# Weight transfers between x and h stores, low halves and row weights exchanged between two engines, another layout of the one-hot tile

## The edit

SyncE loads the large up, large down and small down weights in 8 parts, 4 of them ahead of the first h store and two after each of the first two; h is stored once for each group of four blocks. The run of dummy matmuls before the tiles goes from 60 to 20. All low halves are made by VectorE, 4 before the tiles and one in each tile; the products that give a mixed tile's row weights and indices move from VectorE to GpSimd. tile_hot has its four slots innermost. In the routing stage the logits come before the row transposes, ScalarE does the last group's exponentials before its copies, the chosen probabilities and ranks are made ahead of the placing, and the last group's weights ahead of all tile_hot.

```diff
-    KEEP, KEEP_BEFORE_ROWS, KEEP_BEFORE_TILES = 4, 40, 60
+    KEEP, KEEP_BEFORE_ROWS, KEEP_BEFORE_TILES = 4, 40, 20
...
-            tile_hot = sb_late("tile_hot", [P, RING, TOP_K, TILES], F16)
+            tile_hot = sb_late("tile_hot", [P, RING, TILES, TOP_K], F16)
...
-            def store_h(b):
-                sp.wait_ge(rows_copied, b + 1)
-                sp.wait_ge(weights_put, 2 * (b // UNROLL + 1))
-                sp.dma_start(h_dram[b * P:(b + 1) * P, :], h_sb[:, b % H_RING, :]).then_inc(h_stored[b // UNROLL], 16)
...
+            def load_weights(n):
+                e = slice(n * EXPERTS // WEIGHT_PARTS, (n + 1) * EXPERTS // WEIGHT_PARTS)
+                sp.dma_start(w_large_up[:, e], large_up[:, e]).then_inc(weights_loaded, 16)
+                sp.dma_start(w_large_down[:, e], large_down[:, e]).then_inc(weights_loaded, 16)
+                c = slice(n * CHUNKS // WEIGHT_PARTS, (n + 1) * CHUNKS // WEIGHT_PARTS)
+                sp.dma_start(w_small_down[:, c], small_down[:, c]).then_inc(small_down_loaded, 16)
+            def store_h(g):
+                sp.wait_ge(rows_copied, UNROLL * (g + 1))
+                sp.wait_ge(weights_put, 2 * (g + 1))
+                half = g % 2 * UNROLL
+                rows = h_dram[g * UNROLL * P:(g + 1) * UNROLL * P, :].rearrange("(u p) d -> p u d", p=P)
+                sp.dma_start(rows, h_sb[:, half:half + UNROLL, :]).then_inc(h_stored[g], 16)
             sp.dma_start(w_small_up[:, :, :, :], small_up).then_inc(small_up_loaded, 16)
...
-            for g in range(GROUPS):
-                for j in range(UNROLL):
-                    load_weights(g * UNROLL + j)
-                for j in range(UNROLL):
-                    store_h(g * UNROLL + j)
-            sp.dma_start(w_large_down[:, :, :], large_down).then_inc(weights_loaded, 16)
+            for n in range(WEIGHT_PARTS // 2):
+                load_weights(n)
+            for g in range(GROUPS):
+                store_h(g)
+                for n in range(WEIGHT_PARTS // 2 + 2 * g, min(WEIGHT_PARTS // 2 + 2 * g + 2, WEIGHT_PARTS)):
+                    load_weights(n)
...
-            def make_low(c):
-                pool.wait_ge(w_high_made, c + 1)
-                pool.tensor_tensor(w_low[:, c], w_small_up[:, c], w_high[:, c].bitcast(F32), ALU.subtract)\
-                    .then_inc(low_by_pool, 1)
+            def weigh_mixed(t):
+                j, row = t % UNROLL, h_tile[:, t % H_RING, :]
+                pool.wait_ge(gathered[t % H_RING], 16 * (t // H_RING + 1))
+                if t >= UNROLL:
+                    pool.wait_ge(hidden_ready, t - UNROLL + 1)
+                    pool.wait_ge(scattered[j], 16 * (t // UNROLL))
+                pool.tensor_tensor(mixed_weight[:, j, 0:2], row[:, D + 2 * t:D + 2 * t + 2], rows_of[:, t, :], ALU.mult)
+                index = D + EXPERTS + 2 * t
+                pool.tensor_tensor(mixed_index[:, j, :], row[:, index:index + 2], index_of[:, t, :], ALU.mult)\
+                    .then_inc(mixed_step, 1)
+                pool.wait_ge(mixed_step, t + 1)
+                pool.tensor_scalar(scatter_index[:, j:j + 1], mixed_index[:, j, 0:1], mixed_index[:, j, 1:2], None, ALU.add)
+                pool.tensor_tensor(mixed_weight[:, j, 2:3], mixed_weight[:, j, 0:1], mixed_weight[:, j, 1:2], ALU.add)\
+                    .then_inc(mixed_weighed, 1)
...
             for t in range(H_AHEAD):
                 gather(t)
+            pool.wait_ge(masks_ready, 1)
+            weigh_mixed(0)
+            weigh_mixed(1)
             for t in range(TILES):
-                if VECTOR_LOWS + t < CHUNKS:
-                    make_low(VECTOR_LOWS + t)
...
+                if t + 2 < MIXED:
+                    weigh_mixed(t + 2)
...
+                if g + 1 < GROUPS:
+                    copy_rows(g)
+                    exponents(g)
+                else:
+                    exponents(g)
+                    copy_rows(g)
...
                 route(g)
+                pick(g)
                 place(g)
                 if g + 1 < GROUPS:
                     weigh(g)
...
                 dve.tensor_tensor(tile_hot[:, b % RING, :, :],
-                                  iota_half[:, 0:TILES].unsqueeze(1).broadcast_to([P, TOP_K, TILES]),
-                                  slot_tile[:, b, :].unsqueeze(2).broadcast_to([P, TOP_K, TILES]), ALU.is_equal)\
+                                  iota_tile[:, :, :],
+                                  slot_tile[:, b, :].unsqueeze(1).broadcast_to([P, TILES, TOP_K]), ALU.is_equal)\
                     .then_inc(tile_hots, 1)
-            for b in range(2 * RING):
-                make_tile_hot(b)
             weigh(GROUPS - 1)
-            for b in range(2 * RING, BLOCKS):
+            for b in range(BLOCKS):
                 make_tile_hot(b)
...
                 if t < MIXED:
-                    weigh_mixed(t)
+                    dve.wait_ge(mixed_weighed, t + 1)
...
                 if t + 1 < TILES:
                     multiply(t + 1)
+                if LOWS_BEFORE + t < CHUNKS:
+                    make_low(LOWS_BEFORE + t)
...
-            def finish_group(g, first=False):
+            def finish_group(g):
                 pe.wait_ge(hT_copied, KC * (g + 1))
+                if g:
+                    pe.wait_ge(shifted_ready, g)
                 for j in range(UNROLL):
...
                     for c in range(KC):
                         last = pe.matmul(bank[5][:, j * EXPERTS:(j + 1) * EXPERTS], hT[:, c, j, :],
                                          w_gate[:, c, :], start=c == 0, stop=c == KC - 1)
                 last.then_inc(logits_ready, 1)
+                for b in range(g * UNROLL, (g + 1) * UNROLL):
+                    if b >= 2:
+                        pe.wait_ge(rows_copied, b - 1)
+                    for c in range(KC):
+                        last = pe.transpose(bank[3 + b % 2][:, c * P:(c + 1) * P], hT[:, c, b % UNROLL, :], identity[:, :])
+                    last.then_inc(rows_ready, 1)
...
-                    last = pe.matmul(table, row_hot[:, b, k, :], tile_hot[:, b % RING, k, :], start=False, stop=False)
+                    last = pe.matmul(table, row_hot[:, b, k, :], tile_hot[:, b % RING, :, k], start=False, stop=False)
```

More of the change, by code:

```diff
@@ L57, in moe_kernel @@
     SPLIT_FIRST = CHUNKS * 5 // 8
-    VECTOR_LOWS = 4
+    LOWS_BEFORE = 4
     POOL_HOTS = TOP_K - 1
@@ L71, in moe_kernel @@
     FILLER, TAKEN = -1.0, -2.0
-    BLOCK_EXPERTS, BLOCK_CHUNKS = EXPERTS // BLOCKS, CHUNKS // BLOCKS
+    WEIGHT_PARTS = 8
     ROUTE_STEPS = 8
-    KEEP, KEEP_BEFORE_ROWS, KEEP_BEFORE_TILES = 4, 40, 60
-    WEIGH_STEPS = 3
+    KEEP, KEEP_BEFORE_ROWS, KEEP_BEFORE_TILES = 4, 40, 20
+    WEIGH_STEPS = 2
     PLACE_STEPS = 5
@@ L148, in moe_kernel @@
             iota_half = sb_late("iota_half", [P, P], F16)
+            iota_tile = sb_late("iota_tile", [P, TILES, TOP_K], F16)
             probs = sb_late("probs", [P, UNROLL, EXPERTS])
@@ L201, in moe_kernel @@
         index_of = sb("index_of", [P, CHUNKS, 2])
-        mixed_weight = sb("mixed_weight", [P, 2, 3])
-        mixed_index = sb("mixed_index", [P, 2, 2])
+        mixed_weight = sb("mixed_weight", [P, UNROLL, 3])
+        mixed_index = sb("mixed_index", [P, UNROLL, 2])
         scatter_index = sb("scatter_index", [P, UNROLL], I32)
@@ L228, in moe_kernel @@
         mixed_step = sem("mixed_step")
-        mixed_indexed = sem("mixed_indexed")
+        mixed_weighed = sem("mixed_weighed")
         squared = sem("squared")
@@ L234, in moe_kernel @@
         w_high_made = sem("w_high_made")
-        low_by_pool = sem("low_by_pool")
         low_by_vector = sem("low_by_vector")
@@ L319, in _ @@
                 sp.dma_start(rows[:, D + EXPERTS:], spare_index[:, v, :]).then_inc(spare_rows_stored, 16)
-            sp.dma_start(w_small_up[:, :, :, :], small_up).then_inc(small_up_loaded, 16)
-            def store_h(b):
-                sp.wait_ge(rows_copied, b + 1)
-                sp.wait_ge(weights_put, 2 * (b // UNROLL + 1))
-                sp.dma_start(h_dram[b * P:(b + 1) * P, :], h_sb[:, b % H_RING, :]).then_inc(h_stored[b // UNROLL], 16)
[L329 to L334, removed]
@@ L390, in _ @@
             iota(iota_half[:, :], [[1, P]], 0, 0).then_inc(iotas_made, 1)
+            iota(iota_tile[:, :, :], [[1, TILES], [0, TOP_K]], 0, 0).then_inc(iotas_made, 1)
             iota(token_value[:, :], [[P, BLOCKS]], 1, 1).then_inc(iotas_made, 1)
@@ L398, in _ @@
             pool.memset(zeros[:, :], 0.0).then_inc(constants_made, 1)
-            pool.wait_ge(iotas_made, 11)
+            pool.wait_ge(iotas_made, 12)
             for b in range(BLOCKS):
@@ L420, in scatter @@
                     y_sb[:, j, :], None).then_inc(scattered[j], 16)
-            def make_low(c):
-                pool.wait_ge(w_high_made, c + 1)
-                pool.tensor_tensor(w_low[:, c], w_small_up[:, c], w_high[:, c].bitcast(F32), ALU.subtract)\
-                    .then_inc(low_by_pool, 1)
```

(53 more changed lines are left out.)

## What the kernel has to compute

```python
h = x @ W.T + s[idx] * ((x @ A[idx].T) @ Bm[idx].T)       # 2048 tokens, 256 features
logits = h @ gate_w.T                                     # 32 experts
rw = softmax(logits); sel = top_k(sigmoid(logits), 4)
w = rw[sel] / rw[sel].sum()
cw_large[token, sel] += w                                 # 32 experts, 96 wide
cw_small[token, sel // 2] += w                            # 16 chunks, 128 wide
moe = lambda Wg, Wu, Wd, cw: sum_e((silu(h @ Wg[e]) * (h @ Wu[e]) * cw[:, e]) @ Wd[e])
out = x + moe(large, cw_large) + 0.05 * moe(small, cw_small)
```

## Where the time went without the edit

| what | value |
|---|---|
| median of 3 runs | 366.64 us |
| profiled execution, its own time | 367.17 us |
| its span | 365.4 us |
| PE (TensorE matmul) busy | 309.0 us, 85% |
| DVE (VectorE) busy | 218.4 us, 60% |
| POOL (GpSimd) busy | 217.8 us, 60% |
| ACT (ScalarE) busy | 142.5 us, 39% |
| w_large_down transfer | 1 issue, 3072 KB |

### Its profile

The page is one execution under the profiler, slowest core; times in us unless marked ns, Lnnn a source line. Parts: engine busy times, 40 slices in busy tenths (PEclk is TensorE's granted clock), DMA queues, the critical chain, the costliest instruction groups (busy, mean ns, idle before and its releaser), DMA issues.

```text
span 365.4 us, 6867 instructions
## 1 busy us (share of the span) xinstructions
PE 309.0 (85%) x1829; PEld 253.0 (69%) x1829; DVE 218.4 (60%) x751; ACT 142.5 (39%) x419; POOL 217.8 (60%) x248
## 2 busy tenths in 40 slices
PE   3999839698799999999999999999999999993000
PEld 1455424353577777789999999999999999992000
DVE  1257888970467676765555555555565555551695
ACT  0537756600344423324444444444444444441000
POOL 3008999544068778647777777777767777753000
PEclk9999976879899999999999999999999999999555
DMA  7995785099212424345333333333323333321998
GB/s 242 441 368 173 259 287 192 2 256 199 72 47 65 128 79 122 91 131 157 113 110 121 102 112 113 114 116 109 118 88 113 117 111 117 113 94 48 372 414 359
DMA packets 20931, 58.29 MB, mean 160 GB/s; under 512 B 4928, under 2 KB 9792, under 8 KB 20672
## 3 DMA queue, kind: packets, MB, share of 16 engines
q1 hardware_dynamic: 12496, 33.95, 27.1%
q0 software_dynamic: 7680, 23.60, 20.7%
q10 hardware_dynamic: 720, 0.30, 0.3%
HBM read 41.98 MB, written 15.86 MB: 158 GB/s over the span
## 4 chain that ended last, share of the span: by engine, by line
PE 66%; DVE 13%; DMA 11%; issue 4%; SPq 2%; ACT 2%; DVEq 0%; POOLq 0%; ACTq 0%
PE bank L1090 14%; PE bank L1109 11%; PE bank L1144 8%; PE bank L1146 8%; DMA w_large_down<-large_down 5%; PE bank L1066 5%; DMA y_back<-y_rows 4%; PE bank L1099 4%; PE bank L1124 3%; PE bank L964 3%; PE bank L952 2%; PE bank L1126 2%; PE bank L1140 2%; SPq L356 2%; PE bank L972 1%
## 5 line engine op out<-in xcount | busy, mean ns | idle before, releaser
L418 POOL DMA_INDIRECT y_rows<-y_sb,scatter_index x80 | 81.3, 1017 | 58.7 <-ACT y_sb L567 32.4
L411 POOL DMA_INDIRECT h_tile<-h_rows,gather_table x80 | 78.0, 975 | 32.7 <-issue 16.5
L538 ACT ACTIVATE tileT_high<-tileT 128x256 fp32r<-128x256 f32 x80 | 33.3, 416 | 119.4 <-DVE tileT L869 119.4
L1090 PE MATMUL bank<-w_high,tileT_high 128*128 (+1 forms) x160 | 72.2, 451 | 0.0
L1109 PE MATMUL bank<-w_large_up,tileT 128*128 x256 | 62.6, 326 | 0.0
L861 DVE TENSOR_TENSOR tileT_low<-tileT,tileT_high 128x256 fp32r<-128x256 f32 x80 | 39.1, 489 | 38.7 <-ACT tileT_high L538 38.7
L918 DVE COPY hiddenT<-bank 96x128 f32<-96x128 f32 (+1 forms) x80 | 25.1, 314 | 51.5 <-PE bank L1126 51.5
L406 POOL TENSOR_SCALAR row_hot<-iota_half,slot_row,token_value 128x128 f16<-128x128 f16 x48 | 39.4, 833 | 25.2 <-DVE slot_row L733 25.1
L1109 PEld LDWEIGHTS bank<-w_large_up,tileT 128*128 128x128 f32 x256 | 43.4, 189 | 3.6
L1090 PE MATMUL bank<-w_low,tileT_high 128*128 (+1 forms) x160 | 45.1, 282 | 0.0
L869 DVE COPY tileT<-bank 128x256 f32<-128x256 f32 x80 | 32.8, 410 | 13.5 <-PE bank L1066 13.5
(11 more groups left out here) (172 smaller groups left out, 532.2 us busy)
## 6 DMA issues: line engine op xcount, KB each, us to landing
y_back<-y_rows SPq DMA_DIRECT2D x16, 512.0 KB, 9.9
w_large_up<-large_up SPq DMA_DIRECT2D x16, 384.0 KB, 5.3
w_small_up<-small_up SPq DMA_DIRECT2D x1, 4096.0 KB, 14.5
w_large_down<-large_down SPq DMA_DIRECT2D x1, 3072.0 KB, 18.3
h_rows<-h_sb SPq DMA_DIRECT2D x16, 160.0 KB, 1.9
xT<-x_blocks SPq DMA_DIRECT2D x4, 512.0 KB, 7.1
w_small_down<-small_down SPq DMA_DIRECT2D x16, 128.0 KB, 5.1
x_back<-x_rows SPq DMA_DIRECT2D x4, 512.0 KB, 4.0
```

What stands on the lines that cost most here:

```text
L411: pool.indirect_dma_start(h_tile[:, t % H_RING, :], None, h_dram[:, :], bass.IndirectOffsetOnAxis(gather_table[:, t:t + 1].bitcast(U32), 0))\
L418: pool.indirect_dma_start(y_dram[:, :], bass.IndirectOffsetOnAxis(scatter_index[:, j:j + 1].bitcast(U32), 0), y_sb[:, j, :], None).then_in ...
L538: nc.scalar.activation(tileT_high[:, t % 2, :, :], tileT[:, t % 2, :, :], ACT.Copy)\
L1090: last = pe.matmul(out, rows[:, j, part, :], rhs(w, part), start=t < MIXED and c == 0 and n == 0, stop=c == KC - 1 and n == len(small) - 1 ...
```

## On the chip

Run time went down by 3.6%.

The kernel after takes 354.02 us (median, 353.69 to 354.31) beside 366.73 us of the kernel before on the same chip: 0.9638 of its time, 95% interval 0.961 to 0.9666. The profiled execution has a span of 351.9 us (365.4 before).

What follows compares the result with a forecast made beforehand. The prediction took the w_large_down transfer behind the last h store to bound the start of the tiles. Gains of 12.1 + 2 + 3 = 17.1 us were to bring 366.6 to 349.5 us, range 345 to 354.

Steps and rivals of the forecast that it cites:

- The main cause: Up to the first expert tile: w_large_down loaded early, the tile stage released by the gather at 80.5 us, 12.1 us gained.
- The step that failed: Early loads: eight weight parts use idle queue time ahead of the last stores; w_large_down complete before 70 us.
- The new order of routing: Routing stage: counted at nothing; the selection moves into a wait, but the row transposes stand in one block.
- The layout of tile_hot: Path to the row table: slots innermost take a third off sixteen builds' 6.6 us, 2 us; strided reads could return some.
- The mixed tiles: Mixed experts' tiles: low halves on VectorE, small products on GpSimd; most of 3.7 us back, 3 us.
- The way to end slower that was named: Late row weights from GpSimd hold each of 16 mixed tiles about 1.3 us longer: 373 us; slower given 0.03.

## Afterwards

### Why the prediction was right in direction and too large by 4.5 us

Forecast were 349.5 us (345 to 354); measured were 354.02 us, at the upper end of the range. The gain was 12.7 us in place of 17.1. That it came so near is in part luck: the stretches that were to gain gave 19.0 us (11.6, 4.3 and 3.1) where 17.1 were forecast, and a loss of 5.3 us that was not forecast stood against them.

**The main cause is the one forecast.** In the kernel before, the 3 MB transfer of w_large_down was issued behind the last h store and took 18.25 us; the first tile began only when it had landed, and the first gather, 15.0 us on its way beside it, came in at the same time. Loaded in parts among the early transfers it is out of the way: from the first gather to the first tile's transposes it took 15.17 us before and takes 3.56 after, 11.6 us less (forecast: 12.1). A further experiment shows the cause by itself: in a version of the changed kernel whose first h store is not late, putting this one transfer back behind the last store cost 11.4 us (346.22 to 357.65).

**The step that failed: the early loads were taken to be free, because "the queue still has idle time ahead of the last stores".** The idle time was there (DMA share 0.11 from 60 to 75 us in the kernel before), but the parts were put around the first stores, where the share was 0.69 to 0.91 already (three stretches from 20 to 60 us). All weights did land by 68.3 us, as forecast, but the routing paid for it. Four weight parts ahead of the first h store keep the DMA engines full (share 1.04 from 30 to 45 us, 0.77 before), and the store lands 14.4 us after its issue where the four small stores of before took 1.9 each. The buffer has room for two groups only, so ScalarE waits 6.3 us for that store before it can copy the third group, the exponentials stand behind these copies, and VectorE waits for them. TensorE, idle in the same wait, drops to the lower level of its clock (granted clock 0.50 from 42 to 48 us) and loses 1.3 us more. The last row slots come 5.3 us later than before, at 62.92 in place of 57.61 us. With two parts ahead in place of four the store landed in 4.2 us, the slots came at 55.39 us, and the kernel took 346.22 us, 7.8 less than the change as it was made. The error was to look for idle DMA time at the end of the stretch and not to ask who waits for the small transfers in between.

**The new order of routing, counted at nothing, hid part of that loss.** VectorE had the last row slots some 2.2 us earlier under the new order than under the old, both without a late store (55.39 and 57.61 us) and with one (62.92 and 65.17, the latter in the kernel with the new transfers alone). So the late store cost some 7.5 us, of which 5.3 show. The order was not tried alone, so these 2.2 us are read from four traces and not shown by an experiment of their own.

**It is not the queue, and not the new order of the engines.** With the stores on ScalarE's own queue and the weights asked for at the same times, the first store still took 13.5 us and the kernel 354.94. The Trainium skill (DMA: Bandwidth & Descriptors, Rules for kernel authors) says that spreading transfers over the engines' queues does not help bandwidth, because all run on the same 16 DMA engines and interleave. The trace agrees: the DMA share was 1.04 with the store in either queue, and the store, with its queue to itself, got an estimated 48.5 of 340 GB/s. With the new transfers alone on the old order of the engines, a wait of 6.6 us was there as well, and that kernel gained only 0.9%. How the engines divide their time between two full queues was not tried.

**The layout of tile_hot gave what was forecast.** Forecast were 2 us off 6.6; a build went from 0.411 to 0.287 us, 2.0 us for sixteen. The third that was to go had no measurement behind it, so the size is a guess that held, and the layout was not tried alone. The stretch from the last row slots to the first gather shortened by 3.1 us; the rest is argued from the diff, not tried: part of the last group's weighing moved out of it.

**The mixed tiles gave 4.3 us, forecast were 3.** VectorE splits each tile into a high and a low part; a split took 863 ns on average while GpSimd made low halves of the weights and takes 427 without. A tile went from 4.16 to 3.84 us. With the exchange between the two engines alone, on the kernel before, the time was 0.9863 of before (0.9829 to 0.9897), with tiles of 3.85 us. The Trainium skill (SBUF — State Buffer, SBUF: two separate sides) says that VectorE and GpSimd share a port pair as an exclusive lock, held for a whole instruction, and that an operation of VectorE with two inputs in SBUF takes part in it against a GpSimd operation that reads SBUF. The trace agrees: in the kernel before, GpSimd's low half ran from 104.17 to 105.45 us and VectorE's split from 104.60 to 105.75, 1.15 us in place of 0.43, and each of the eleven splits from 104 to 148 us ended 0.29 to 0.31 us behind a low half of GpSimd. Ten tiles of this stretch give 3.1 of the 4.3 us. The rest lies in the tiles ahead of them: some 0.5 us in the first, whose matmuls no longer run at the lower clock behind a wait (1.28 us for two, granted clock 0.50, in place of 0.65), the other 0.6 again where a split ran beside a low half.

**The way to end slower that was named did not come.** It was that GpSimd, busy with gathers and scatters, would make the row weights of the mixed tiles late. GpSimd makes them two tiles ahead, and TensorE is busy in all 57 us from 93 to 150.

### What to carry to other kernels

Idle DMA time late in a stretch does not make early bulk loads free: ask which small transfer is issued into the backlog, and which buffer it frees. A small store that others wait for is kept quick by asking for less before it (4.2 in place of 14.4 us here), not by another queue (13.5 us). And when a large wait is taken away, follow the new chain from its start: here the 11.6 us gained stood against a wait from 38 to 45 us that cost some 7.5.

### What the runs showed of the hardware that was not expected

- A store of 640 KB alone in its queue took 13.5 us while weights filled the DMA engines. A gather, issued by GpSimd while only w_large_down was moving, took 12.9 us in place of 3.2.
- An issue itself can take long: behind w_small_up and three weight parts, one issue by SyncE, of a w_large_up part, took 8.11 us in the kernel after, where the same kind of issue took 0.44 us in front of it.
- TensorE's wait of 5.53 us cost a further 1.3 us by its clock: eight matmuls took 3.60 us in front of it and 4.93 behind it, with a granted clock of 1.00 in front and 0.50 until 48 us.
- With the four slots innermost, the matmuls that read tile_hot with a stride took 253 ns (median) at a granted clock of 1.00 and at 0.50 alike. Without the stride they took 198 ns at 1.00 (68.8 to 70.8 us in the kernel before) and 262 at 0.50 (72.7 to 76 us). The chain of waits goes through VectorE's builds there, so they did not set the pace.
